# First routed layer of an eight-layer kernel on one Trainium2 core: 39 tiles of 128 places become 23 tiles of 256

### Which function is being tuned?

```
layer 0 (routed):  n = layernorm(x)                      # 2048 tokens
                   logits = context @ Wg + bg            # 8 experts, the best 2 of each token, softmax over the two
                   y[t] = sum over the 2 picks of  w * ( relu(n[t] @ W1[e] + b1[e]) @ W2[e] + b2[e] )   # 128 -> 512 -> 128
                   x += tanh(g_xattn[0]) * y
layer 1 (ffn):     n = layernorm(x);  h = relu(n @ w1.T + b1) in fp8;  o = h @ w2.T + b2 in half precision
                   x += tanh(g_ffn[0]) * o
layer 2 (attention over the context), layer 3 (selected linear maps), layers 4 to 7 ...
```

### What does the change do?

The tile becomes `TW` = 256 places, gathered by two transfers of 128 (`TH` = 2); 23 tiles hold the list in the worst case. Each first-layer matmul streams 256 columns. The second layer takes the hidden values as the stationary operand and streams the high and the low second weights side by side (256 columns), and the low hidden values with the high weights (128 columns); DVE adds the two halves of the result (`dve_result0`). Scaling, bias and relu are one ACT instruction for each slice (`act_hidden`); DVE rounds to the high half and subtracts (`dve_parts0`). The gather ring is 3 tiles deep, the ring of float32 hidden values and of results 2.

Around the loop: 24 matmuls of ones stand at the start of PE's list; the second half of the normalising and the low halves of the rows go from ACT and POOL to DVE; ACT makes 8 of the 32 one-hot row matrices; `xT` is loaded ahead of the loop, `l1f_w` in four parts in it, `ctok` behind layer 1; POOL gathers 16 blocks of `rpe` ahead of the loop, none in it, and 8 behind the return; the routing weights are turned behind the loop. In layer 1 the first-layer matmuls of chunk c-1 are put between the steps of chunk c's norm.

```diff
-            for i in range(NT):
-                if i >= RX and i % 2 == 0:
-                    pool.wait_ge(M0["xT_ps"], i - RX + 2)
-                pool.indirect_dma_start(out=xg16[:, i % RX, :, :].rearrange("p r n -> p (r n)"), out_offset=None, in_=xrows_d,
-                                        in_offset=bass.IndirectOffsetOnAxis(ap=gidx[:, i:i + 1], axis=0)).then_inc(s_xg[i // 2 % 3], 16)
-                if i >= RX and i % 3 == 0:
-                    pool_gather(pool, EARLY + i // 3 - 2)
+            for i in range(NT):
+                if i >= RX:
+                    pool.wait_ge(M0["xT_ps"], i - RX + 1)
+                for h in range(TH):
+                    g = TH * i + h
+                    pool.indirect_dma_start(out=xg16[:, i % RX, h, :, :].rearrange("p r n -> p (r n)"), out_offset=None, in_=xrows_d,
+                                            in_offset=bass.IndirectOffsetOnAxis(ap=gidx[:, g:g + 1], axis=0)).then_inc(s_xg[i % RX], 16)
...
         def pe_up0(te, i, at):
-            if i >= 3:
-                te.wait_ge(M0["t"], i - 2)
-            for f in range(FT):
-                    mm = te.matmul(bank(i % 3)[:, f * 128:(f + 1) * 128], w_flat[:, bass.ds(at + (2 * F * a + f * 128), 128)],
+            for u in range(2):
+                if i >= 2:
+                    te.wait_ge(M0["act"], 2 * (i - 2) + u + 1)
+                for f in (2 * u, 2 * u + 1):
+                        mm = te.matmul(hidden_ps(i, u)[:, f % 2, :], w_flat[:, bass.ds(at + (2 * F * a + f * 128), 128)],
...
         def pe_down0(te, i, at):
-            te.wait_ge(M0["lo"], i + 1)
+            both = w_flat[:, bass.ds(at, 4 * F)].rearrange("p (r k) -> p r k", r=2)
+            for h in range(TH):
+                for f in range(FT):
+                    if h == 0 and f % 2 == 0:
+                        te.wait_ge(M0["lo"], 2 * i + f // 2 + 1)
+                    whole = (result_ps(i)[:, h, :, :], hid16[:, i % RH, 0, f, hs_], both[:, :, w2])
+                    first = (result_ps(i)[:, h, 0, :], hid16[:, i % RH, 1, f, hs_], both[:, 0, w2])
...
+        def act_hidden(act, i, u, at):
+            act.wait_ge(M0["up"], 2 * i + u + 1)
+            if i >= RF:
+                act.wait_ge(M0["lo"], 2 * (i - RF) + u + 1)
+            for f in (2 * u, 2 * u + 1):
+                ins_ = act.activation(hid32[:, i % RF, f, :], hidden_ps(i, u)[:, f % 2, :], ACT.Relu,
+                                      bias=wcols[:, bass.ds(at + (COL_AT["l0x_b1"][0] + f), 1)], scale=1 / W_UP)
+            ins_.then_inc(M0["act"], 1)
...
+        def dve_parts0(dve, i, u):
+            dve.wait_ge(M0["act"], 2 * i + u + 1)
+            if i >= RH:
+                dve.wait_ge(M0["down"], i - RH + 1)
+            dve.tensor_copy(hid16[:, i % RH, 0, fs, :], hid32[:, i % RF, fs, :]).then_inc(M0["hi"], 1)
+            dve.wait_ge(M0["hi"], 2 * i + u + 1)
+            dve.tensor_tensor(hid16[:, i % RH, 1, fs, :], hid32[:, i % RF, fs, :], hid16[:, i % RH, 0, fs, :],
+                              SUB).then_inc(M0["lo"], 1)
+
+        def dve_result0(dve, i):
+            dve.wait_ge(M0["down"], i + 1)
+            if i >= RY:
+                dve.wait_ge(s_ys[i % RY], 16 * (i // RY))
+            dve.tensor_reduce(y32[:, i % RY, :, :], result_ps(i).rearrange("p h r d -> p h d r"), AX, ADD).then_inc(M0["y"], 1)
...
         def dve_layer1(dve, link):
                     dve_acc(dve, link, c)
                     dve_moe_out(dve, c)
+                    dve_normed(dve, 1, c, bank(6))
                 if c:
                     dve.wait_ge(F1["o16"], c)
                     dve.scalar_tensor_tensor(xT[:, cs(k)], o16[:, k % 2, :], gt[:, 1:2], xT[:, cs(k)], MUL, ADD).then_inc(s_x, 1)
-                if c < NCH:
-                    dve_normed(dve, 1, c, bank(6))
```

More of the change, by code:

```diff
@@ L123, in tok @@
             return slice(b * S, (b + 1) * S)
-        LOADS = {"route": 2, "ctx": 3, "cols": 1, "const": 3, "early": 4, "later": 2, "l3": 3}
-        LOADS.update({"%s%d" % (k, h): 2 for k in ("xrow", "cT") for h in range(2)})
+        LOADS = {"route": 2, "ctx": 3, "cols": 1, "const": 4, "early": 4, "later": 5, "l3": 3}
+        LOADS.update({"%s%d" % (k, h): 1 for k in ("xrow", "cT") for h in range(2)})
         LOADS.update({"experts%d" % j: 8 if stop > 5 else 4 for j in range(E // 2)})
@@ new lines, in act_layer0 @@
+            act_w_hi(act, 1)
+            act.wait_ge(R0["dve_step"], DVE_PLACE)
+            first = PICKS * B - ACT_ROWS
+            for k in range(ACT_ROWS):
+                ins_ = act.activation(square16[:, k, :], iota16, ACT.Square, scale=-1.0, bias=row_f[:, first + k:first + k + 1])
+            link(ins_)
+            for k in range(ACT_ROWS):
+                b = (first + k) % B
+                act.activation(row_of[:, first + k, :], square16[:, k, :], ACT.Relu, scale=tokneg[:, b:b + 1],
+                               bias=tokid[:, b:b + 1]).then_inc(R0["act_step"], 1)
@@ L524, in act_layer0 @@
+            for c in range(NCH):
+                act.wait_ge(R0["pe_step"], PE_COMBT + c + 1)
+                act.activation(combT[:, cs(c)], ps[0:E, c * CW:(c + 1) * CW], ACT.Copy).then_inc(R0["act_step"], 1)
             loaded(act, "const")
@@ L723, in act_layer1, with relu @@
                 act.activation(kT[:, 0, cs(c)], bank(6), ACT.Copy).then_inc(A2["hi"], 1)
+            def relu(c, f):
+                act.wait_ge(F1["up"], FT * c + f + 1)
+                if c >= 2:
+                    act.wait_ge(F1["down"], c - 1)
+                act.activation(hq[:, c % 2, f, :], bank(f), ACT.Relu, bias=col("l0f_b1", f), saturate=False).then_inc(F1["act"], 1)
             for c in range(NCH + 1):
+                if c:
+                    relu(c - 1, 0)
                 if c < NCH:
```

352 lines of the change are left out of this document (174 added, 178 removed).

### What did one profiled run look like?

The page is one execution under the profiler, slowest core; times in us unless marked ns, Lnnn a source line. Parts: engine busy times, 40 slices in busy tenths (PEclk is TensorE's granted clock), DMA queues, the critical chain, the costliest instruction groups (busy, mean ns, idle before and its releaser), DMA issues.

```text
span 843.1 us, 14227 instructions
## 1 busy us (share of the span) xinstructions
PE 709.7 (84%) x5205; PEld 467.5 (55%) x5205; DVE 539.6 (64%) x974; ACT 512.2 (61%) x1047; POOL 328.2 (39%) x307
## 2 busy tenths in 40 slices
PE   3376978758786998999987999998899999888967
PEld 3155756523233555545547956665588877666632
DVE  3974544433226887568886668886797335666677
ACT  5242443313363777634575387765688578999867
POOL 3174541277108888877750000005994004000000
PEclk9997998977996999999998999998999999999999
DMA  7623382121001111111110000034000000000001
GB/s 235 213 54 95 115 95 48 44 54 50 0 1 29 30 30 34 46 50 46 46 33 1 2 1 1 2 100 153 1 1 2 1 1 1 1 1 1 0 1 50
DMA packets 23699, 35.21 MB, mean 42 GB/s; under 512 B 5208, under 2 KB 13792, under 8 KB 23376
## 3 DMA queue, kind: packets, MB, share of 16 engines
q1 hardware_dynamic: 17264, 21.25, 8.8%
q0 software_dynamic: 6368, 13.05, 6.4%
HBM read 29.63 MB, written 4.65 MB: 41 GB/s over the span
## 4 chain that ended last, share of the span: by engine, by line
PE 62%; ACT 13%; DVE 12%; POOL 4%; issue 4%; DMA 3%; SPq 0%; ACTq 0%; DVEq 0%; POOLq 0%
PE ps L1128 7%; PE ps L420 4%; PE ps L410 4%; PE ps L1334 3%; PE ps L1371 3%; PE ps L711 3%; PE ps L1840 3%; PE ps L2104 2%; PE ps L1791 2%; PE ps L1362 2%; DMA big<-normed_rows,pe 2%; POOL pe L1267 2%; PE ps L207 2%; PE ps L203 2%; PE ps L816 2%
## 5 line engine op out<-in xcount | busy, mean ns | idle before, releaser
L1267 POOL DMA_INDIRECT pe<-in_rpe,idx x128 | 133.1, 1040 | 37.4 <-issue 34.8
L370 POOL DMA_INDIRECT big<-normed_rows,pe x39 | 39.7, 1018 | 60.3 <-PE ps L397 33.8
L614 DVE SCALAR_TENSOR_TENSOR big<-ps,wcols 128x512 f32<-128x512 f32 x39 | 26.9, 690 | 54.3 <-PE ps L410 54.3
L513 ACT ACTIVATE big<-big 128x512 f16<-128x512 f32 x39 | 24.6, 630 | 57.1 <-DVE big L614 57.1
L1128 PE MATMUL ps<-nT,l1f_w 128*128 128x512 f32 x128 | 58.1, 592 | 0.0
L1730 POOL TENSOR_SCALAR big<-big,wcols 128x256 f32<-128x256 f32 x1 | 0.9, 937 | 133.0 <-DMA big<-in_l3f_w 133.0
L1005 ACT ACTIVATE big<-ps 128x1024 f32<-128x1024 f32 x32 | 32.7, 1023 | 26.4 <-PE ps L813 26.3
L420 PE MATMUL ps<-big 128*128 x468 | 44.9, 231 | 2.4 <-ACT big L485 2.1
L410 PE MATMUL ps<-big 128*128 128x128 f16 x468 | 46.6, 237 | 0.1
L1474 ACT ACTIVATE big<-ps,small 128x128 f32<-128x128 f32 x128 | 34.8, 383 | 17.4 <-PE ps L1362 17.4
L382 POOL DMA_INDIRECT pe<-tile_results,pe x32 | 30.3, 946 | 32.5 <-DMA tile_results<-big 23.0
(11 more groups left out here) (411 smaller groups left out, 1930.9 us busy)
## 6 DMA issues: line engine op xcount, KB each, us to landing
pe<-in_l2f_w SPq DMA_DIRECT2D x16, 256.0 KB, 6.5
tile_results<-big SPq DMA_DIRECT2D x19, 128.0 KB, 1.8
big<-in_l0x_w SPq DMA_DIRECT2D x8, 256.0 KB, 5.8
pe<-in_rpe,idx POOLq DMA_INDIRECT x128
pe<-in_xrow SPq DMA_DIRECT2D x4, 256.0 KB, 3.8
cT<-in_cT SPq DMA_DIRECT2D x4, 256.0 KB, 6.1
normed_rows<-pe SPq DMA_DIRECT2D x4, 256.0 KB, 2.4
nT<-in_l0x_w SPq DMA_DIRECT2D x4, 256.0 KB, 3.9
```

The costliest lines, as they stand in the source:

```text
L370: pool.indirect_dma_start(out=xg16[:, i % RX, :, :].rearrange("p r n -> p (r n)"), out_offset=None, in_=xrows_d, in_offset=bass.IndirectOf ...
L1267: pool.indirect_dma_start(out=pe[:, v * D:(v + 1) * D], out_offset=None, in_=ins["rpe"], in_offset=bass.IndirectOffsetOnAxis(ap=idx[:, v:v ...
```

### How fast was the old version?

| what | value |
|---|---|
| median of three runs | 840.8 us |
| the profiled execution's own time | 844.93 us |
| its span in the profile | 843.1 us |
| PE busy | 709.7 us, 84% |
| DVE, ACT, POOL busy | 539.6 us, 512.2 us, 328.2 us |
| mean granted PE clock | 0.945 |
| HBM traffic over the span | 41 GB/s |

### Faster or slower?

Change in run time: -3.2%.

The changed kernel takes 813.9 us (median of 10 runs, 810.5 to 821.9) where the kernel before, beside it on the same chip, takes 841.8: a ratio of 0.968, 95% interval 0.964 to 0.972. In a second set of runs it was 813.0 against 841.8, 0.965 (0.960 to 0.969). The prediction was 820 us, 803 to 834.

A forecast was written before the change was run, and what follows sets the result against it. PE's list was taken to pace the loop, the rest being waits. Prelude -2.6, loop -22.8, keys +2.3 and layer 1 +2 sum to -21.1; 844.9 became 823.8, scaled to 820 us, range 803 to 834.

The forecast's parts named there:

- Prelude: Ahead of the loop: -2.6 us, between -6 and +1, with the first gather at 36 and the first up at 45.5.
- The 3.5 us for the earlier start: In the prelude: logits come earlier through loading `x` first and 24 matmuls ahead of L445; 3.5 us, between 0 and 5.
- Loop: Tile loop: 88 us against 110.8, so -22.8, bounds 82 to 96; six steps of 4.3, seventeen of 3.4.
- 12 x 0.094 + 20 x 0.112 = 3.37: PE in the loop: us a new tile, from 12 matmuls of 128 columns and 20 of 256; two old tiles took 4.88.
- five hand-offs on DVE: DVE in the loop: an estimate that raised a tile's five operations from 2.9 to some 3.1 us.
- 3.4 + 4: In the loop's sum: a step of 3.4 us, plus about 4 for the first tile's way and the last one's end.
- Low halves without cover: First six loop steps: each also carries an L533 of 1.22 us on DVE, no longer hidden under PE; 4.3 us each.
- Loads and gathers: In the loop: waits for `xT` (6.4) and rows (up to 6.9) go; gathers hide. Rival, gathers bound: 827 us, chance 0.12.
- the ring of three: Rival in the loop: gathers land too late, step 5 us, total 850; chance 0.05 together with the other slower way.
- Keys: Behind the loop: turning the routing weights there makes the key chain and layer 1 late; +2.3 us, between +0.6 and +4.
- Layer 1: Interleaved order: updates wait behind the current chunk's norm; 66.7 us, +2, from -3.6 at full pace to +8 at half.
- Later layers: After layer 1: no new work, 0 us; moved `rpe` transfers and `ctok` stay covered, 2.5 us if that cover failed.

The follow-up runs named there:

- e0: The changed kernel unaltered, run again for a second profile; 813.0 us, 0.965 of the kernel before.
- e4: The changed kernel with the wait of e1, without the 48 warming matmuls ahead of the logits; 816.4 us, 0.970 of the kernel before.
- e7: The changed kernel with the wait of e1, second weights' halves not read side by side (24 matmuls of 128 columns a tile); 815.5 us, ratio 0.967.
- e8: The kernel before with the places of the experts' weights written into the program, not taken from a register; 834.3 us, ratio 0.989.
- e6: The kernel before with only the loads moved: xT ahead of the tiles, l1f_w in quarters during them, ctok behind layer 1; 827.0 us, ratio 0.980.
- e1: The changed kernel with POOL's first three key spreads for layer 2 waiting for DVE's fourth weighted sum of layer 1; 813.4 us, 0.966 of the kernel before.
- e10: The changed kernel with the wait of e1, three more experts' low halves made on DVE ahead of the tiles; 810.1 us, 0.961 of the kernel before.
- e2: The changed kernel with the wait of e1 and layer 1 on PE, ACT and DVE in its old order; 812.9 us, 0.965 of the kernel before.

### Why the prediction came out right, and where its steps missed

The total came out 6 us below the forecast and inside the range. That is not the same as each step being right: the loop missed by -7.7 us and layer 1 by +6.4, and that the two nearly cancel in the profiled sum (-24.7 for -21.1) is luck. The profiled execution of e0, without the collision, spans 810.5 us, 32.6 less than that of before.

**Prelude, right in total.** The first gather came at 34.56 (forecast 36), the comparison beside which POOL used to run takes 0.29 us (L571), and the first up came at 44.76 (45.5), 10.2 us behind the first gather for 9.5. The 3.5 us for the earlier start stood for `x` loaded first and the warming together; e4 shows 1.7 at the gather for the warming, and no run tests the other.

**Loop, the engine right, its price wrong.** The term "12 x 0.094 + 20 x 0.112 = 3.37" has the wrong price for the narrow matmuls: 0.094 was matmul plus register instruction. With 0.055, as e7 and e8 show, it is 12 x 0.055 + 20 x 0.11 = 2.86, the step that was measured. I had called PE's list of matmuls the pace; it was PE's list of instructions. The 0.2 us for five hand-offs on DVE was the second error (2.72 for 3.1). Over 17 steps, 3.4 for 2.86 is 9 us; the loop was put at 88 and took 80.3. This also alters what the change is: it does more matmul columns (23 x 6,656 for 39 x 3,328), but 23 x 12 register instructions for 39 x 16, and as the step of 2.86 is the sum of its matmuls, these are covered. Some of the 9 us is given back: four later steps of 3.1 to 4.6 us are 3.3 longer in all, and from the last up, at 115.81, to the end of the loop are 9.2 us, where the sum had 3.4 + 4.

**Low halves without cover, half right.** Three steps of 4.2 us, not six of 4.3, with PE waiting for DVE as foretold:

```profile
PE ps L415 <- DVE big L558: 5.0, 6, 1.2
DVE big L649 <- DMA tile_results<-big: 4.4, 3, 1.8
```

(us in all, times, longest.) The earlier ones took 2.8 to 3.4, as the sums only start with the fourth tile. The second row is a wait that I had not named: the ring of two results makes DVE wait for stores.

**Loads and gathers, right.** No wait of PE within the loop is over 2 us (1.6 at most), and e6 shows moving loads in the kernel before to be worth about half of the gain. A gather took 1.06 on average, some 1.4 and more, and was no bound; the ring of three did not starve.

**Keys, inside the bounds.** +2.7 in the first profile, at a granted clock of 0.74; in e0 and e1 the stretch is 19.0 and 18.7 us at 0.91, for 17.3 before at 0.90. So 1.3 to 1.6 us are the change, where I had 2.3, and the rest goes with the lower clock (e7 and e10 show 20.8 and 20.5 us at 0.75).

**Layer 1, the order right, a collision missed.** +2 was forecast for the order, and e2 shows 2.0. The working holds as well: from sum to sum the chunks of e1 take 14.2, 16.0 and 16.2 us and the last part 20.6, where it had 14.3, 15.7, 15.7 and 21. The other 6.1 us of the first profile are POOL's spreads on top of DVE's sum. The prediction knew that two-input operations of DVE and POOL hold each other, but looked for it only at the gathers of the loop, and said that POOL's work behind layer 1 lies under waiting. The spreads themselves were not changed. They start 31.9 us earlier than before (177.03 for 208.91), and DVE's third sum only 29.8 (174.84 for 204.61), so the 2.3 us that lay between the end of the sum and the spreads were used up. In reading the Trainium skill's page "SBUF — State Buffer" I had weighed only the rounding copy; its section "Who interferes with whom" counts a DVE instruction with two SBUF inputs as well, against a GpSimd instruction that reads SBUF.

**Later layers.** The 2.0 us less there are no more than executions differ by: the same instructions take 598.5 us in e0, 596.9 in e1 and 602.7 in e2. Much of that goes with the granted clock. In 120 us in the middle of these layers it is 0.96 before (from 551 us), in the changed kernel (from 520) and in e2 (from 512), and 1.00 in e0 (from 512) and e1 (from 510). Why it falls there in some executions stays open.

### What carries over to other kernels?

Before a price per instruction is carried into a new shape, look at what else the engine's queue holds between those instructions: here a step looked like matmul time and was register arithmetic. When a stage gets shorter, go through the work that follows it on the engines off the path, too, and ask which two-input operation it will now meet. A long wait in the table is worth only what the next wait behind it leaves: ask what the engine would have waited for next.

### What did the runs show of the hardware?

- Matmuls of 128x128x128 in half precision with new weights each follow one another at 0.055 to 0.056 us when nothing stands between them, those of 256 columns at 0.11 (at a granted clock of 1.00, in e7 and e8).
- A register instruction on PE's queue lasts 0.046 us. Eight among twelve narrow matmuls stretched the group from 0.67 to 0.98 us; eight that ran ahead of 24, under wide ones, added nothing (1.34 us).
- A DVE operation of 0.35 us with two SBUF inputs once took 6.43 beside three POOL instructions in a row (5.61 us); one that reads PSUM and SBUF ran among three such POOL instructions in its usual 0.75.
- In the other direction one L558 of DVE stretched POOL's issue of a gather from 0.94 to 1.96 us.
